# An eight-core recurrent + mixture-of-experts kernel: weight staging split into a transfer half and a cast half, one step earlier

## What was changed

The staging routine for the experts' weights becomes two: one that issues the transfer (at the end of steps `tb` = 1, 2 and 3), and one that casts what has been transferred (first thing of the next step). The order of the matrices shifts: next expert's gate at 1, its up at 2, its down at 3. The staging of `dmat` at the end keeps the old routine.

```diff
+            PEND = []
+
+            def wstage_dma(m):
+                nonlocal n_sx
+                src, kind = w_src(m)
+                nch = 8 if kind == "gu" else 4
+                if cast_last[0]:
+                    SY.wait(sv, cast_last[0])
+                else:
+                    SY.wait(sv, PHASE_A_V)
+                SY.op("dma_start",
+                      out=xt_buf[:, :].rearrange("p (c t) -> p c t", c=nch),
+                      in_=src).inc(sx, 16)
+                n_sx += 1
+                PEND.append((m, kind, m % 5, 16 * n_sx))
+
+            def wstage_cast():
+                m, kind, slot, sxt = PEND.pop(0)
+                nch, wch = (8, 512) if kind == "gu" else (4, 1024)
+                V.wait(sx, sxt)
+                r = RETIRE.get(m - 5)
+                if r:
+                    V.wait(spe, r)
+                for c in range(nch):
+                    kk = V.op("tensor_copy",
+                              warena[:, slot * 4096 + c * wch:
+                                     slot * 4096 + (c + 1) * wch],
+                              xt_buf[:, c * wch:(c + 1) * wch])
+                CAST_T[m] = kk.inc(sv, 1)
+                cast_last[0] = CAST_T[m]
...
@@ emit_step
+                if PEND:
+                    wstage_cast()
                 if e > 0:
                     t_wait_bank(4)
...
-                if tb == 0:
-                    m = 3 * e + 2
+                if tb == 1:
+                    m = 3 * (e + 1)
                 elif tb == 2:
-                    m = 3 * (e + 1)
+                    m = 3 * (e + 1) + 1
                 elif tb == 3:
-                    m = 3 * (e + 1) + 1
+                    m = 3 * (e + 1) + 2
                 else:
                     m = -1
                 if 4 <= m < 3 * (E + 1):
-                    wstage(m, RETIRE.get(m - 5))
+                    wstage_dma(m)
```

## What the kernel has to compute

```python
xn = _layernorm(x, axis=-1)
u  = jnp.einsum('btd,ds->bts', xn, B)          # h = sigmoid(A_diag)*h + u, along t
s  = jnp.einsum('bts,sd->btd', hs, C) + jnp.einsum('btd,de->bte', xn, D)
# ffn(xn): 16 experts, all computed, top 2 weighted in; one shared expert
router = sigmoid(xn @ gate_w + gate_b); top_k(router, 2), normalised
mlp = (silu(xn @ wg) * (xn @ wu)) @ wd
g = _silu(xn + mlp_shared + sum_of_two_weighted_experts)
out = x + s * g
```

## Baseline

| what | value |
|---|---|
| measured, median of 2 runs | 2019.86 us (2010.7 to 2029.01) |
| the profiled execution's own time | 1955.78 us |
| its span, slowest core | 1953.9 us |
| TensorE matmul (PE) busy | 1616.6 us, 83% |
| VectorE (DVE) busy | 959.0 us, 49% |
| ScalarE (ACT) busy | 200.4 us, 10% |
| chain that ended last | PE 78%, DVE 10% |
| mean granted TensorE clock, slowest core | 0.929 |

### One profiled run, no edit

One profiled execution on the slowest core, in us unless ns is written; L12 is line 12 of the kernel. 1 busy time (PEld: TensorE's weight loads), 2 busy tenths in 40 slices (PEclk: granted clock), 3 DMA queues, 4 the chain that ended last, 5 costly groups with the idle time before them and its releaser, 6 DMA issues.

```text
span 1953.9 us, 18637 instructions; the slowest of 8 cores (1947.5 to 1953.9 us)
## 1 busy us (share of the span) xinstructions
PE 1616.6 (83%) x7074; PEld 691.3 (35%) x7074; DVE 959.0 (49%) x1982; ACT 200.4 (10%) x355; POOL 28.0 (1%) x32
## 2 busy tenths in 40 slices
PE   0142357698989898989889898989898989899987
PEld 0000023243434343434334343434343434343432
DVE  0267633455445454545454554555554544554532
ACT  0000011110101010101001010101010101010111
POOL 1000000000000000000000000000000000000012
PEclk9965678899999999999999999999999999999999
DMA  9821100112121222221212212121212221212058
GB/s 155 138 81 58 57 15 1 44 43 87 44 86 44 87 66 80 71 86 44 86 44 87 75 55 87 44 86 44 86 44 87 72 83 62 87 43 87 1 99 117
DMA packets 58873, 134.78 MB, mean 69 GB/s; under 512 B 3793, under 2 KB 8018, under 8 KB 57762
## 3 DMA queue, kind: packets, MB, share of 16 engines
q1 hardware_dynamic: 48354, 120.66, 19.1%
q0 software_dynamic: 10432, 12.95, 4.8%
HBM read 129.76 MB, written 16.78 MB: 75 GB/s over the span
## 4 chain that ended last, share of the span: by engine, by line
PE 78%; DVE 10%; another core or an unknown queue 4%; DMA 3%; issue 2%; DVEq 2%; ACT 1%; POOLq 0%; ACTq 0%; SPq 0%
PE pb L58 78%; DMA out<-inter_sb 3%; DVE warena L58 2%; DVE acc L58 2%; DVEq L70 2%; DVE inter_sb L58 1%; DVE x L58 1%; DVE xnT L58 1%; DVE xb L58 0%; DMA xt_buf<-dmat 0%; DMA xt_buf<-xt 0%; DVE rD L58 0%; DVE rA L58 0%; ACT L58 0%
## 5 line engine op out<-in xcount | busy, mean ns | idle before, releaser
L58 PE MATMUL pb<-xnT,warena 128*128 128x512 bf16 x4608 | 1063.0, 390 | 91.4 <-DVE warena L58 87.9
L58 PEld LDWEIGHTS pb<-xnT,warena 128*128 128x128 bf16 x4608 | 452.9, 100 | 665.6 <-issue 168.6
L58 DVE TENSOR_TENSOR t_sb<-silu_sb,pb 128x512 bf16<-128x512 bf16 x272 | 186.5, 686 | 671.0 <-ACT silu_sb L58 671.0
L58 PE MATMUL pb<-inter_sb,warena 128*128 128x512 bf16 x2176 | 491.5, 379 | 2.5 <-DVE acc L58 2.5
L58 DVE TENSOR_TENSOR acc<-acc,pb 128x512 f32<-128x512 f32 x576 | 368.7, 683 | 107.7 <-PE pb L58 107.4
L58 PEld LDWEIGHTS pb<-inter_sb,warena 128*128 128x128 bf16 x2176 | 212.7, 98 | 259.8 <-issue 4.5
L58 ACT ACTIVATE silu_sb<-pb 128x512 bf16<-128x512 f32 x272 | 162.4, 597 | 1359.5 <-PE pb L58 1359.5
L58 DVE CAST warena<-xt_buf 128x512 bf16<-128x512 f32 (+1 forms) x320 | 130.5, 477 | 1.5 <-DMA xt_buf<-dmat 1.5
L58 PE MATMUL pb<-xb,onesc 128*1 128x512 bf16 (+1 forms) x40 | 21.7, 543 | 97.3 <-DVE x L58 97.3
L58 DVE TENSOR_TENSOR inter_sb<-t_sb,m_sb 128x512 bf16<-128x512 bf16 x256 | 91.7, 420 | 5.9
L58 PE MATMUL pb<-xnT,bsb 128*64 128x512 bf16 (+1 forms) x40 | 16.3, 588 | 56.2 <-DVEq L58 56.2
(11 more groups left out here) (68 smaller groups left out, 228.1 us busy)
## 6 DMA issues: line engine op xcount, KB each, us to landing
xt_buf<-ewu SPq DMA_DIRECT2D x16, 2048.0 KB
xt_buf<-ewd SPq DMA_DIRECT2D x16, 2048.0 KB
xt_buf<-ewg SPq DMA_DIRECT2D x15, 2048.0 KB
out<-xt SPq DMA_DIRECT2D x1, 8192.0 KB
xt_buf<-xt SPq DMA_DIRECT2D x8, 1024.0 KB, 7.9
out<-inter_sb POOLq DMA_DIRECT2D x16, 512.0 KB, 6.8
xt_buf<-dmat SPq DMA_DIRECT2D x2, 2048.0 KB
xt_buf<-xt SPq DMA_DIRECT2D x2, 512.0 KB, 66.7
```

The costliest lines, as they stand in the source:

```text
L58: return Inst(getattr(self.real, name)(*a, **kw))
```

## A guess before measuring

TensorE was taken to set the pace of the 68 expert steps; 16 x 7.8 = 125 us, 6.4%, gave 1831 us profiled, or 1891 us from the timed 2019.86 us. Predicted: 1885 us, range 1825 to 1920.

## On the chip

Change in run time: -6.7%.

| | before | after |
|---|---|---|
| measured, median | 2030.54 us (10 runs, 1957.44 to 2063.61) | 1838.97 us (11 runs, 1835.94 to 1909.08) |
| ratio of the runs kept (see below) | | 0.9329, interval 0.9277 to 0.9381 |
| the profiled execution's own time | 1955.78 us | 1837.83 us |
| its span | 1953.9 us | 1836.0 us |
| mean granted TensorE clock, slowest core | 0.929 | 0.955 |

The kernel became faster: by 6.7% in the ratio, and by 6.0% from one profiled execution to the other (1955.78 to 1837.83 us).

The account below looks back on a forecast made before the run.

Parts of the forecast that it names:

- The hole and its place: At 16 changes of expert TensorE waits for VectorE's up cast, 5.5 us each (93.5 us with one end wait); this goes.
- The split moves nothing: Staging of experts' weights: separating transfer from cast gains nothing by itself, since SyncE issued transfers on its own already.
- The casts cost nothing in their new places: Casts opening a step run under 7.08 us of gate and up matmuls; the down cast is needed two steps later.
- The half clock behind the hole: After each change of expert, TensorE's granted clock averages 0.61 in a 7 us window, part of it at 1.2 GHz.
- The size of a hole: Two windows around each change of expert lack 38 matmuls, 7.8 us at the full rate.
- The sum: Over all changes of expert: 16 x 7.8 = 125 us of the profiled 1955.78 us, 6.4%, giving 1831 us.
- The time named: Whole kernel, timed: 1885 us, range 1825 to 1920; faster by over 2% given 0.94.
- the 3%: Whole kernel: timed runs lie about 3% above the profiled one, so 6.4% off 2019.86 us is 1891 us.
- The way to miss: VectorE blocks at step starts on slow transfers, 48 stagings, 2.6 us late each, leaving 2020 us; within 2%: 0.04.
- The 13 us: Weight transfers finish about 13 us after issue, against a 21 us step; held to speak against VectorE blocking.

## Afterwards

### Why the prediction was right

The main cause of the measured outcome: at each of 16 changes of expert TensorE waited for the cast of the next up matrix, which VectorE ran at the end of the step before; the new order runs that cast a step earlier, under other matmuls, and 7.47 us per change, 119.5 us in all, went away (the expert stretch fell from 1451.6 to 1332.1 us). With the new order alone and the old single staging routine, the stretch took 1332.0 us. With the split alone and the old order it took 1451.6 us. And with the whole change made but TensorE told to wait at each change of expert for a cast that it does not need yet, it took 1451.3 us again.

- **The hole and its place: right.** The waits of TensorE on casts fell from 17 to 1, and from 93.5 to 7.4 us.
- **The split moves nothing: right.** The split alone, measured beside the kernel before, took 1962.53 us against 1957.61 us, with the same hole of 5.54 us. SyncE, which issues the transfers, waited 48 times for the staging buffer to come free, before as after, so it had run ahead all along.
- **The casts cost nothing in their new places: right.** The expert steps after the change follow each other at 21.14 us, the step without a hole of before (956.24 to 977.38 us there, routing-weight matmul to routing-weight matmul). The down cast, which now falls at the change of expert, runs under 7.08 us of gate and up matmuls.
- **The half clock behind the hole: right, and shown.** After 5.53 us of idleness the weight loads came 0.43 us apart, the pace of 1.2 GHz, and the first block took 9.06 us instead of 7.08 us. With 22 useless matmuls put into each hole of the kernel before, and the real work starting only 0.1 us sooner, the block took 7.07 us and the stretch 32.5 us less. So of 119.5 us, 87.9 are waiting and the other 31.6 are about what the clock cost. The Trainium skill, "TensorE: Matmul & The Clock Gate", section "HAM oscillation — how this bites in real kernels", describes a loop that waits at each tile and starts each time at half rate. The trace of the kernel before agrees, with a window at a granted clock of 0.61 behind the hole.
- **The size of a hole: a little too large.** The prediction took 7.8 us from 38 matmuls missing in two windows of 7 us; the stretch gives 7.47 us. A count of whole matmuls at the edges of two windows is good to one or two, 0.2 us each. The sum was 125 us instead of 119.5; with 1.6 us that the head and tail grew, that is why the time on the profile's own scale came to 1837.83 us and not to the 1831 us of the sum.
- **The time named: in the range, but 46 us too high.** The likeliest time was set at 1885 us, against a measured median of 1838.97 us. The step that failed was to carry the 3% by which the timed runs of before lay above their profile (2019.86 against 1955.78 us) over to the kernel after. Its own runs begin at 1835.94 us, and their median is 0.1% above its profiled execution. Nor was the 3% a property of the kernel before, whose lowest timed run, 1957.44 us, is 0.1% above its profile. The range was wide enough for both scales. That the ratio says 6.7%, near the 6.4% forecast, is luck in part: one of the runs of before in it took 1984.24 us, and from profile to profile the gain is 6.0%.
- **The way to miss did not come.** The prediction's rival was that VectorE would block at a step's start on a transfer that had not landed, in all stagings (47 of experts' matrices; the prediction counted 48). In the kernel after VectorE waits for no weight transfer of an expert; its only such wait is 3.3 us for `dmat` at the end, 1.5 us before. The 13 us set against this rival were the length of two windows, an upper bound: the `dmat` transfer of the same 2 MB took 9.5 us in the chain of the kernel after.

### What to carry to other kernels

Where one engine prepares the operands of another in program order, look at which piece is prepared last before it is needed, and rotate the order of the pieces, so that the one at the boundary is the one needed latest; splitting a transfer from its use was worth nothing here, because the queue that issues it already ran ahead. Price a hole of TensorE by the stretch it lengthens, not by its idle time: here 5.5 us of waiting cost 7.5 us. Where such a hole can't be closed, matmuls of no use in it can win back the part that is the clock (2.0 us each here). Making such a hole a little shorter need not pay at all: 4.4 us less waiting gave 0.3 us here.

### What the runs showed of the hardware that was not expected

A shorter hole did not shorten the time. When TensorE was made to wait at each change of expert for the down cast instead of the up cast, its 16 waits came to 83.5 us (on core 3) instead of 87.9 us, 4.4 us less, but the expert stretch only fell from 1451.6 to 1451.3 us.

```profile
L58 PE MATMUL pb<-xnT,warena 128*128 128x512 bf16 x4608 | 1066.8, 391 | 87.0 <-DVE warena L58 83.5 <-DVE t_sb L58 3.5
```

The block behind the hole took the difference back: 9.32 us behind a hole of 5.27 us, 9.06 us behind one of 5.53 us, in the pair of changes shown above. The full pace came back 4.63 us after the work had resumed behind the shorter hole and 4.15 us behind the longer one, so not at a fixed time after the start of the work. The other changes of expert say the same. Behind holes of one length the block grew from change to change, from 8.99 us at the second to 9.33 us with the shorter holes and from 8.79 to 9.06 us with the longer ones, until in both kernels the changes followed each other at 92.15 us, whichever the hole. What sets the moment at which the clock comes back was not tried and stays open.
